# Last attention batch: value run of batch 14 placed behind score 15, ScalarE's copy of tile 7 three places forward, last values head by head

## The chip, the cores and the metric

The kernel runs on one core of a Trainium2 chip. The metric is the device time of one execution in microseconds (us); lower is better. One execution is also recorded by the hardware profiler, and its span (first to last instruction of the program) is a little shorter than its device time.

## The reference

Sixteen batches x[16, 512, 128] go through two layers. The first normalizes, projects and runs eight Euler steps of a graph equation. The second, the only one that this change touches, is an attention of 4 heads of 32 channels over the 512 nodes of each batch:

```python
qkv = h @ W
q, k, v = (qkv[0], qkv[1], qkv[2])
mask = jnp.where(adj == 0, -jnp.inf, 0.0)
scores = jnp.einsum('bhid,bhjd->bhij', q, k) / np.sqrt(HEAD_DIM) + mask
attn = jax.nn.softmax(scores, axis=-1)
out = jnp.einsum('bhij,bhjd->bhid', attn, v)
x = x + out.transpose(0, 2, 1, 3).reshape(Bn, Nn, OUT_DIM)
```

## The kernel before

Each engine has its own instruction stream, written out by hand, and they meet at semaphores. After a setup stage and the stage of the graph equation comes `attention_stage`, which handles batch after batch, `b` = 0 to 15. A batch has 16 tiles, n = 4 it + h: query block `it` (128 rows) of head h. For each tile:

- TensorE computes the score (`score`, L1659, 128x512) into one of three PSUM banks `ps_s`.
- VectorE adds the mask, takes the row maximum and writes to the ring `s_ring` (`masked_max`, L1645).
- ScalarE takes the exponential with the row sum (L1625).
- TensorE turns the tile in four transposes into one of four banks `ps_t` (`transposes`, L89 of the helper `turned`), LAG = 5 tiles behind the score.
- ScalarE or VectorE copies it to `p_t` in SBUF (L1611, L1673); `COPIER` says which engine, `COPY_AT` at which place in its stream. Tile 7 is ScalarE's, at place 15. `transposes(n)` waits for the copy of tile n - 4, whose bank it takes.

The values of a batch come one batch later: `PV_AT` puts 8 calls of the value product (L1764) behind score 8 and 8 behind score 14, with the four heads in turn for each key block j, and head hh in the array's columns 32 hh to 32 hh + 31 (`tile_position`). The 8 calls give the first and then the second two key blocks. ScalarE copies the result (L1621, at place 15), TensorE turns it back two batches later (`turn_out`, at place 3), VectorE divides by the row sums (`finish`, L1684), GpSimd adds the residual (L1596), SyncE's queue stores it (L1559).

Behind batch 15 each engine has a `tail`, as nothing is left to hide its steps. TensorE's: transposes of tile 11, `turn_out(14)`, transposes of tile 12, then `last_values`, which forms the values of batch 15 in two halves of 256 query rows (L1777, matmuls of 256 columns): half 0 for key blocks 0 and 1, transposes of tiles 13 to 15, half 0 for key blocks 2 and 3, half 1 whole. Then per half ScalarE's copy (L1635), two turns, VectorE's product and addition (L1715, L1720) and the store (L1577). Half 0 lies in bank `ps_s[0]`, half 1 in `ps_s[2]`. Half 0 needs tiles 0 to 7, half 1 tiles 8 to 15.

Of the kernel before, what the change touches and what calls it, by code (L numbers as in the profile page):

```python
# [31 lines left out]
ACT = mybir.ActivationFunctionType  # L32

B, N, D = 16, 512, 128
HEADS = 4
# [1400 lines left out]
def attention_stage(nc, ctx, sem, x1_dram, qk_dram, v_dram, out, keep):  # L1436
# [14 lines left out]
    for mine in (ACT_TILES, DVE_TILES):  # L1451
# [47 lines left out]
    last_pv, last_copy, last_turn, last_div, last_add, last_out = (  # L1499
        sem(n) for n in ("last_pv", "last_copy", "last_turn", "last_div", "last_add", "last_out"))  # L1500
    LAST_B, LAST_PAR = B - 1, (B - 1) % 2

    def run(eng, batch, tail, overlay=False):

# [13 lines left out]
    def started(b, ago):  # L1518

        return not (isinstance(b, int) and b < ago)  # L1520
# [87 lines left out]
    def scalar(act):  # L1608
        def copy(m, b, par):
            dst, src = copy_tile(act, m, b, par)  # L1610
            act.activation(dst, src, ACT.Copy).then_inc(t_act, 1)  # L1611

        def batch(b, par):
            for n in range(TILES):
                for m, back in tiles_before(n, ACT_TILES):
                    if started(b, back):
                        copy(m, b - back, (par + back) % 2)
                if n == OCOPY_AT and started(b, 1):
                    wait(act, pv_mm, CREDIT + b)
                    wait(act, o_mm, CREDIT + b - 1)  # L1620
                    act.activation(o_t[:, :], ps_o[:, :], ACT.Copy).then_inc(o_copy, 1)  # L1621
                wait(act, s_max, TILES * b + n + 1)
                if n == 0:
                    wait(act, rl_done, b - 1)
                act.activation(s_ring[:, n % RING, :], s_ring[:, n % RING, :], ACT.Exp,  # L1625
                               bias=low[:, n:n + 1], scale=-1.0, accum_out=lsum[par][:, n:n + 1]).then_inc(p_done, 1)

        def tail():
            for m in ACT_TILES:
                if COPY_AT[m] >= TILES:  # L1630
                    copy(m, LAST_B, LAST_PAR)
            wait(act, o_mm, CREDIT + LAST_B)
            for half in range(2):
                wait(act, last_pv, half + 1)
                act.activation(o_t[:, half * HALF:(half + 1) * HALF], ps_s[2 * half][:, 0:HALF], ACT.Copy).then_inc(last_copy, 1)  # L1635

        act.sem_inc(o_copy, CREDIT)
        run(act, batch, tail, overlay=True)
# [30 lines left out]
    def vector(dve):  # L1669

        def copy(m, b, par):
            dst, src = copy_tile(dve, m, b, par)
            dve.tensor_copy(dst, src).then_inc(t_dve, 1)  # L1673

        def recip(c, cp):
            wait(dve, p_done, TILES * (c + 1))
            wait(dve, o_div, CREDIT + c)
            dve.reciprocal(l_rec[:, :], lsum[cp][:, :]).then_inc(rl_done, 1)

        def finish(c, cp):  # L1680
            wait(dve, rl_done, c + 1)
            wait(dve, o_mm, CREDIT + c + 1)
            wait(dve, o_out[cp], CREDIT + parity_count(c, cp, 16) - 16)
            dve.tensor_tensor(o_n[cp][:, :].rearrange("p (a e) -> p a e", e=HD),  # L1684
                              ps_n[:, :].rearrange("p (a e) -> p a e", e=HD),
                              l_rec[:, :].rearrange("p (a o) -> p a o", o=1).to_broadcast([128, TILES, HD]),
                              ALU.mult).then_inc(o_div, 1)

        def batch(b, par):
            for n in range(TILES):  # L1690
                for m, back in tiles_before(n, DVE_TILES):
                    if started(b, back):
                        copy(m, b - back, (par + back) % 2)
                if n == RECIP_AT and started(b, 1):
                    recip(b - 1, 1 - par)
                if started(b, 1) or n >= EARLY_TILES:
                    masked_max(dve, n, b)
                if n == FIN_AT and started(b, 2):
                    finish(b - 2, par)

        def tail():
            late = [m for m in DVE_TILES if COPY_AT[m] >= TILES]
            for m in late[:-1]:
                copy(m, LAST_B, LAST_PAR)
            finish(B - 2, 0)
            copy(late[-1], LAST_B, LAST_PAR)
            recip(LAST_B, LAST_PAR)
            wait(dve, rl_done, B)
            wait(dve, o_out[LAST_PAR], CREDIT + 16 * (LAST_B // 2))
            wait(dve, x_in[LAST_PAR], 16 * (LAST_B // 2 + 1))  # L1710
            for half in range(2):
                cols = slice(half * HALF, (half + 1) * HALF)
                heads = TILES // 2
                wait(dve, last_turn, half + 1)
                dve.tensor_tensor(o_n[LAST_PAR][:, cols].rearrange("p (a e) -> p a e", e=HD),  # L1715
                                  last_bank[half][:, cols].rearrange("p (a e) -> p a e", e=HD),
                                  l_rec[:, half * heads:(half + 1) * heads].rearrange("p (a o) -> p a o", o=1).to_broadcast([128, heads, HD]),
                                  ALU.mult).then_inc(last_div, 1)
                wait(dve, last_div, half + 1)
                dve.tensor_tensor(o_n[LAST_PAR][:, cols], o_n[LAST_PAR][:, cols], x1[LAST_PAR][:, cols], ALU.add).then_inc(last_add, 1)  # L1720

        dve.sem_inc(o_div, CREDIT)
        run(dve, batch, tail, overlay=True)

    def tensor(pe):
# [13 lines left out]
        def turn_out(c):  # L1739
# [2 lines left out]
                mm = turned(pe, ps_n[:, t * 128:(t + 1) * 128], o_raw[:, t * 128:(t + 1) * 128], ident_r)  # L1742
            mm.then_inc(o_mm, 1)

        def batch(b, par):
            c, cp = b - 1, 1 - par
            for n in range(TILES):
# [3 lines left out]
                    transposes(n - LAG, b)  # L1751
                elif started(b, 1):
                    transposes(TILES + n - LAG, c)
                for k in range(*PV_RANGE[n]) if started(b, 1) else ():

                    j, hh = divmod(k, HEADS)
                    if k == 0:
                        wait(pe, *keep["bank_free"][S_BANKS + T_BANKS])
                        for m in (ACT_TILES[-1], DVE_TILES[-1]):
                            wait(pe, *copied(m, c))  # L1760
                        wait(pe, v_in[cp], parity_count(c, cp, 16))
                        wait(pe, o_div, CREDIT + c)
                    cols = slice(HD * hh, HD * (hh + 1))
                    mm = pe.matmul(ps_o[cols, :], v_sb[cp][:, j, cols], p_t[cp][:, hh, j, :],  # L1764
                                   start=(j == 0), stop=(j == T - 1), tile_position=(0, HD * hh))
                    if k == HEADS * T - 1:
                        mm.then_inc(pv_mm, 1)
                if n == OT_AT and started(b, 2):
                    turn_out(b - 2)

        def last_values(half, lo, hi):

            rows = slice(half * HALF, (half + 1) * HALF)
            for j in range(lo, hi):
                for hh in range(HEADS):
                    cols = slice(HD * hh, HD * (hh + 1))
                    mm = pe.matmul(ps_s[2 * half][cols, 0:HALF], v_sb[LAST_PAR][:, j, cols], p_t[LAST_PAR][:, hh, j, rows],  # L1777
                                   start=(j == 0), stop=(j == T - 1), tile_position=(0, HD * hh))
            if hi == T:
                mm.then_inc(last_pv, 1)  # L1780

        def tail():
            early = TILES // 2 - 1
            transposes(TILES - LAG, LAST_B)
            turn_out(B - 2)
            transposes(TILES - LAG + 1, LAST_B)
            for mine in (ACT_TILES, DVE_TILES):
                wait(pe, *copied(max(m for m in mine if m <= early), LAST_B))
            wait(pe, v_in[LAST_PAR], 16 * (LAST_B // 2 + 1))
            wait(pe, s_max, TILES * LAST_B + 13)  # L1790
            last_values(0, 0, T // 2)
            for n in range(TILES - LAG + 2, TILES):
                transposes(n, LAST_B)
            last_values(0, T // 2, T)
            for m in (ACT_TILES[-1], DVE_TILES[-1]):
                wait(pe, *copied(m, LAST_B))
            wait(pe, s_max, TILES * B)
            last_values(1, 0, T)
            for half in range(2):
                wait(pe, last_copy, half + 1)  # L1800
                if half:
                    wait(pe, o_div, CREDIT + LAST_B)
                for t in range(half * T // 2, (half + 1) * T // 2):
                    mm = turned(pe, last_bank[half][:, t * 128:(t + 1) * 128], o_raw[:, t * 128:(t + 1) * 128], ident_r)
                mm.then_inc(last_turn, 1)

        pe.sem_inc(pv_mm, CREDIT)
        pe.sem_inc(o_mm, CREDIT)
# [89 lines left out]
```

## Time and profile before

| | us |
|---|---|
| median of 3 runs | 638.56 (638.47 to 639.58) |
| profiled execution | 638.66 |
| its span | 636.9 |
| TensorE busy | 611.7 (96%) |
| VectorE busy | 455.8 (72%) |
| ScalarE busy | 411.3 (65%) |

PE is TensorE's matmuls, PEld its weight loads, DVE VectorE, ACT ScalarE, POOL GpSimd, SPq SyncE's DMA queue. Times of rows are us from the start of the span. The ends of matmuls are modelled: a matmul's record reaches past the start of the next one. L1777 is line 1777 of the kernel.

### The profile page before, as it was taken

The page shows a single profiled execution, that of the slowest core. Times are in us where ns is not written, and L with a number is a line of the kernel's source. Part 1 is how long each engine was busy: PE and PEld are TensorE (multiplying, and loading weights), DVE is VectorE, ACT ScalarE, POOL GpSimd, SP SyncE. Part 2 cuts the span into 40 slices and gives each one's busy share as a digit, 9 for nine tenths or more (in the row PEclk, how much of TensorE's full clock was granted, in tenths as well). Part 3 has the DMA queues.
Part 4 walks back from the last instruction along what each step waited for, and adds up shares of the span by engine and source line. Part 5 has one row for each costly group of instructions (what it writes and reads, how often), then busy time and mean ns, then how long its engine had stood idle before and what let it go on. Part 6 is the DMA issues. An engine that isn't in the chain of part 4 may idle for free.

```text
span 636.9 us, 12984 instructions
## 1 busy us (share of the span) xinstructions
PE 611.7 (96%) x3743; PEld 474.7 (75%) x3743; DVE 455.8 (72%) x1303; ACT 411.3 (65%) x987; POOL 128.3 (20%) x122
## 2 busy tenths in 40 slices
PE   8999999999999999999999898999999999999997
PEld 6688987899878998788997666666666666666664
DVE  6766453555545456363342699999999999999995
ACT  6344332523546225462132689999999999999995
POOL 6331253022520134301133500010000000000000
PEclk9999999999999999999999998999999999999999
DMA  3010200311444113340117899888888888888831
GB/s 120 18 51 16 67 18 1 116 33 34 166 149 149 32 33 117 140 160 12 34 59 240 172 356 344 182 192 184 189 184 185 185 185 184 184 187 184 187 94 41
DMA packets 48804, 82.58 MB, mean 130 GB/s; under 512 B 5120, under 2 KB 13952, under 8 KB 48640
## 3 DMA queue, kind: packets, MB, share of 16 engines
q1 hardware_dynamic: 48336, 82.07, 48.4%
q8 instruction: 18, 0.29, 0.2%
q14 instruction: 18, 0.15, 0.1%
q10 hardware_dynamic: 432, 0.07, 0.1%
HBM read 52.76 MB, written 29.36 MB: 129 GB/s over the span
## 4 chain that ended last, share of the span: by engine, by line
PE 59%; ACT 29%; issue 8%; DVE 2%; DMA 1%; ACTq 0%; DVEq 0%
ACT v L1625 19%; ACT p_t L1611 8%; PE ps_v L108 6%; PE ps_v L110 6%; PE ps_v L109 6%; PE ps_u L108 5%; PE ps_u L110 5%; PE ps_u L109 5%; PE ps_z L1300 5%; PE ps_z L1305 5%; PE ps_z L1301 4%; PE ps_p L567 3%; PE ps_k L89 1%; PE ps_t L89 1%; PE ps_s L1659 1%
## 5 line engine op out<-in xcount | busy, mean ns | idle before, releaser
L1625 ACT ACTIVATE v<-v,low 128x512 f32<-128x512 f32 x256 | 183.9, 732 | 0.2 <-DVE low L1645 0.2
L1645 DVE CUSTOM_DVE_ANT_0 v<-ps_s,pL 128x512 f32<-128x512 f32 x256 | 167.4, 682 | 4.8 <-issue 2.3
L89 PEld LDWEIGHTS ps_t<-ident,v_raw 128*128 128x128 f32 x1024 | 112.8, 141 | 44.0 <-ACT p_t L1611 10.5
L89 PE MATMUL ps_t<-ident,v_raw 128*128 128x128 f32 x1024 | 122.3, 243 | 13.1 <-ACT p_t L1611 10.9
L1659 PE MATMUL ps_s<-pL,pH 128*128 128x512 f32 x256 | 123.0, 481 | 2.6 <-DVE low L1645 1.3
L1673 DVE COPY p_t<-ps_t 128x512 f32<-128x512 f32 x128 | 87.9, 687 | 1.5 <-PE ps_t L89 1.5
L1611 ACT ACTIVATE p_t<-ps_t 128x512 f32<-128x512 f32 x128 | 76.3, 596 | 1.4 <-PE ps_t L89 1.2
L1659 PEld LDWEIGHTS ps_s<-pL,pH 128*128 128x128 f32 x256 | 48.2, 189 | 31.1 <-DVE low L1645 17.4
L1596 POOL TENSOR_TENSOR o_n<-o_n,x 128x512 f32<-128x512 f32 x15 | 19.4, 1291 | 251.9 <-DVE o_n L1684 251.9
L1133 DVE TENSOR_TENSOR ut<-ps_u,ut 128x512 fp32r<-128x512 f32 x44 | 30.4, 690 | 51.4 <-ACT ut L982 51.4
L108 PE MATMUL ps_v<-rH,ut 128*128 128x384 f32 x192 | 64.9, 338 | 0.0
L110 PE MATMUL ps_v<-rH,ut 128*128 128x384 f32 x192 | 64.5, 336 | 0.0
L109 PE MATMUL ps_v<-rL,ut 128*128 128x384 f32 x192 | 64.5, 336 | 0.0
L1764 PE MATMUL ps_o<-p_t,v_sb 128*32 128x512 f32 x480 | 57.7, 598 | 0.0
L1211 DVE TENSOR_TENSOR v<-ps_v,g 128x384 f32<-128x384 f32 x64 | 35.6, 556 | 26.1 <-PE ps_v L110 25.4
L982 ACT ACTIVATE ut<-ps_u 128x512 fp32r<-128x512 f32 x44 | 25.7, 592 | 44.0 <-PE ps_u L110 43.6
L1625 ACT ACTIVATION_READ_ACCUMULATOR v<-v,low 128x1 f32 x256 | 53.5, 209 | 0.0
L950 POOL TENSOR_TENSOR v_l<-v,v_h 128x512 fp32r<-128x512 f32 x16 | 20.8, 1298 | 154.7 <-ACT v_h L1089 154.7
L108 PE MATMUL ps_u<-pH,u_h 128*128 128x512 f32 x112 | 44.9, 401 | 0.0
L1089 ACT ACTIVATE v_h<-v 128x512 fp32r<-128x512 f32 x16 | 10.1, 632 | 53.8 <-DVE v L1211 53.8
L110 PE MATMUL ps_u<-pH,u_l 128*128 128x512 f32 x112 | 43.8, 391 | 0.0
L109 PE MATMUL ps_u<-pL,u_h 128*128 128x512 f32 x112 | 43.7, 390 | 0.0
(258 smaller groups left out, 1070.3 us busy)
## 6 DMA issues: line engine op xcount, KB each, us to landing
pH<-qk_dram SPq DMA_DIRECT2D x64, 256.0 KB, 6.8
pL<-qk_dram SPq DMA_DIRECT2D x64, 256.0 KB, 7.7
qk_dram<-qk SPq DMA_DIRECT2D x12, 512.0 KB, 3.3
x_ln<-in_x SPq DMA_DIRECT2D x16, 256.0 KB, 2.9
x_res<-in_x SPq DMA_DIRECT2D x16, 256.0 KB, 2.7
x_dram<-v SPq DMA_DIRECT2D x16, 256.0 KB, 3.1
v_sb<-v_dram SPq DMA_DIRECT2D x16, 256.0 KB, 9.4
x<-x_dram SPq DMA_DIRECT2D x16, 256.0 KB, 5.4
```

Of the source, the lines that this page charges most:

```text
L89: return pe.transpose(out.bitcast(F32R), raw, ident[:, :])
L108: eng.matmul(psum, lh, rh, start=(first and n == 0), stop=False)
L109: eng.matmul(psum, lh, rl, start=False, stop=False)
L110: mm = eng.matmul(psum, ll, rh, start=False, stop=(last and n == len(pairs) - 1))
L1211: dve.tensor_tensor(v[:, :, t, b, :], ps_v[t % 2][:, 0:3 * D].rearrange("p (j d) -> p j d", j=3), keep["g"][:, t, :].rearrange("p (j d) -> ...
L1300: pe.matmul(ps_z[t % 2][:, :], high[:, m, rows], src, start=(m == 0), stop=False)
L1611: act.activation(dst, src, ACT.Copy).then_inc(t_act, 1)
L1625: act.activation(s_ring[:, n % RING, :], s_ring[:, n % RING, :], ACT.Exp, bias=low[:, n:n + 1], scale=-1.0, accum_out=lsum[par][:, n:n + 1 ...
L1645: dve.tensor_tensor_reduce(s_ring[:, n % RING, :], ps_s[S_BANK[n]][:, :], mask[:, n // HEADS, :], -SCALE, 3.0e38, ALU.add, ALU.min, low[:, ...
L1659: pe.matmul(ps_s[S_BANK[n]][:, :], q_st[par][:, h, it * 128:(it + 1) * 128], k_st[par][:, h, :], start=True, stop=True).then_inc(s_mm, 1)
L1673: dve.tensor_copy(dst, src).then_inc(t_dve, 1)
L1764: mm = pe.matmul(ps_o[cols, :], v_sb[cp][:, j, cols], p_t[cp][:, hh, j, :], start=(j == 0), stop=(j == T - 1), tile_position=(0, HD * hh))
```

## The change

It touches the last batch alone. The loop over the batches before is as it was.

- TensorE: the second half of batch 14's value run moves from behind score 14 to behind score 15. In the tail the order is: transposes of tiles 11, 12, 13; half 0 for heads 0 and 1; transposes of 14 and 15; half 0 for heads 2 and 3; `turn_out(14)`; half 1 for heads 0 and 1; turns of half 0; half 1 for heads 2 and 3; turns of half 1. `last_values` now takes all four key blocks of one head and then the next head. In half 1 each head waits for its own tile of the last four.
- ScalarE: in batch 15 the copy of tile 7 goes from place 15 to place 12; the copy of batch 14's values goes from ahead of exponential 15 to behind the copy of tile 11 in the tail.
- VectorE: `finish(14)` goes behind the copy of tile 14 in the tail.

```diff
+    HELD_TILE, LAST_RUN = 7, max(PV_AT)
+
+    def is_last(b):
+        return isinstance(b, int) and b == LAST_B
...
+        def values_out(b):
+            wait(act, pv_mm, CREDIT + b)
+            wait(act, o_mm, CREDIT + b - 1)
+            act.activation(o_t[:, :], ps_o[:, :], ACT.Copy).then_inc(o_copy, 1)
+
         def batch(b, par):
+            ending = is_last(b)
             for n in range(TILES):
                 for m, back in tiles_before(n, ACT_TILES):
-                    if started(b, back):
+                    if started(b, back) and not (ending and m == HELD_TILE):
                         copy(m, b - back, (par + back) % 2)
-                if n == OCOPY_AT and started(b, 1):
-                    wait(act, pv_mm, CREDIT + b)
-                    wait(act, o_mm, CREDIT + b - 1)
-                    act.activation(o_t[:, :], ps_o[:, :], ACT.Copy).then_inc(o_copy, 1)
+                if ending and n == HELD_TILE + LAG:
+                    copy(HELD_TILE, b, par)
+                if n == OCOPY_AT and started(b, 1) and not ending:
+                    values_out(b)
...
         def tail():
-            for m in ACT_TILES:
-                if COPY_AT[m] >= TILES:
-                    copy(m, LAST_B, LAST_PAR)
+            late = [m for m in ACT_TILES if COPY_AT[m] >= TILES]
+            copy(late[0], LAST_B, LAST_PAR)
+            values_out(LAST_B)
+            for m in late[1:]:
+                copy(m, LAST_B, LAST_PAR)
...
-            for m in late[:-1]:
+            for m in late:
                 copy(m, LAST_B, LAST_PAR)
             finish(B - 2, 0)
-            copy(late[-1], LAST_B, LAST_PAR)
...
+        def pv_range(n, b):
+
+            if is_last(b) and n >= LAST_RUN:
+                return range(*PV_RANGE[LAST_RUN]) if n == TILES - 1 else ()
+            return range(*PV_RANGE[n])
+
...
-                for k in range(*PV_RANGE[n]) if started(b, 1) else ():
+                for k in pv_range(n, b) if started(b, 1) else ():
...
-        def last_values(half, lo, hi):
+        def last_values(half, heads):
 
             rows = slice(half * HALF, (half + 1) * HALF)
-            for j in range(lo, hi):
-                for hh in range(HEADS):
-                    cols = slice(HD * hh, HD * (hh + 1))
+            for hh in heads:
+                if half:
+                    wait(pe, *copied(TILES - HEADS + hh, LAST_B))
+                cols = slice(HD * hh, HD * (hh + 1))
+                for j in range(T):
                     mm = pe.matmul(ps_s[2 * half][cols, 0:HALF], v_sb[LAST_PAR][:, j, cols], p_t[LAST_PAR][:, hh, j, rows],
                                    start=(j == 0), stop=(j == T - 1), tile_position=(0, HD * hh))
-            if hi == T:
+            if heads[-1] == HEADS - 1:
                 mm.then_inc(last_pv, 1)
 
+        def last_turns(half):
+            wait(pe, last_copy, half + 1)
+            if half:
+                wait(pe, o_div, CREDIT + LAST_B)
+            for t in range(half * T // 2, (half + 1) * T // 2):
+                mm = turned(pe, last_bank[half][:, t * 128:(t + 1) * 128], o_raw[:, t * 128:(t + 1) * 128], ident_r)
+            mm.then_inc(last_turn, 1)
+
         def tail():
-            early = TILES // 2 - 1
-            transposes(TILES - LAG, LAST_B)
-            turn_out(B - 2)
-            transposes(TILES - LAG + 1, LAST_B)
+            for n in range(TILES - LAG, TILES - LAG + 3):
+                transposes(n, LAST_B)
             for mine in (ACT_TILES, DVE_TILES):
-                wait(pe, *copied(max(m for m in mine if m <= early), LAST_B))
+                wait(pe, *copied(max(m for m in mine if m < TILES // 2), LAST_B))
             wait(pe, v_in[LAST_PAR], 16 * (LAST_B // 2 + 1))
             wait(pe, s_max, TILES * LAST_B + 13)
-            last_values(0, 0, T // 2)
-            for n in range(TILES - LAG + 2, TILES):
+            last_values(0, (0, 1))
+            for n in range(TILES - LAG + 3, TILES):
                 transposes(n, LAST_B)
-            last_values(0, T // 2, T)
-            for m in (ACT_TILES[-1], DVE_TILES[-1]):
-                wait(pe, *copied(m, LAST_B))
+            last_values(0, (2, 3))
+            turn_out(B - 2)
             wait(pe, s_max, TILES * B)
-            last_values(1, 0, T)
-            for half in range(2):
-                wait(pe, last_copy, half + 1)
-                if half:
-                    wait(pe, o_div, CREDIT + LAST_B)
-                for t in range(half * T // 2, (half + 1) * T // 2):
-                    mm = turned(pe, last_bank[half][:, t * 128:(t + 1) * 128], o_raw[:, t * 128:(t + 1) * 128], ident_r)
-                mm.then_inc(last_turn, 1)
+            last_values(1, (0, 1))
+            last_turns(0)
+            last_values(1, (2, 3))
+            last_turns(1)
```

## Rows read from the trace of the kernel before

**Rows 1.** Page, part 1: busy us (share), instructions.
```profile
PE 611.7 (96%) x3743; PEld 474.7 (75%) x3743; DVE 455.8 (72%) x1303; ACT 411.3 (65%) x987; POOL 128.3 (20%) x122
```

**Rows 2.** Chain of waits, end: start us, us, what.
```profile
626.41 0.51 PE ps_t L89 x4
...
629.81 2.73 PE ps_s L1777 x48
```

**Rows 3.** Busy us of each engine in one stretch, clock (1.00 full).
```profile
627.61:632.47 4.86, 4.86 (x77) 2.93 (x77) 2.14 (x4) 1.91 (x4) 1.29 (x1) 1.00 0.16 57
```

**Rows 4.** Timeline, scores 14 and 15: start, us, instruction, [idle before <-releaser].
```profile
622.07 0.47 PE L1659 MATMUL ps_s<-pL,pH 128*128 128x512 f32 x1
...
622.86 1.92 PE L1764 MATMUL ps_o<-p_t,v_sb 128*32 128x512 f32 x16
...
623.40 0.09 DVE L1645 DVE_READ_ACCUMULATOR2_ANT low<- 128x1 f32 x1
...
624.71 0.50 PE L1659 MATMUL ps_s<-pL,pH 128*128 128x512 f32 x1
```

**Rows 5.** Timeline, end of batch 15's tiles.
```profile
625.43 0.69 DVE L1645 CUSTOM_DVE_ANT_0 v<-ps_s,pL 128x512 f32<-128x512 f32 x1
625.68 0.59 ACT L1611 ACTIVATE p_t<-ps_t 128x512 f32<-128x512 f32 x1
626.04 0.08 DVE L1645 DVE_READ_ACCUMULATOR2_ANT low<- 128x1 f32 x1
...
626.15 0.59 ACT L1621 ACTIVATE o_t<-ps_o 128x512 f32<-128x512 f32 x1
626.38 0.40 PEld L89 LDWEIGHTS ps_t<-ident,v_raw 128*128 128x128 f32 x4 [1.02 <-ACT v L1625]
...
626.63 0.73 ACT L1625 ACTIVATE v<-v,low 128x512 f32<-128x512 f32 x1
```

**Rows 6.** L1777 by line, then TensorE's timeline cut at 627.8 and uncut.
```profile
L1777 PE MATMUL ps_s<-p_t,v_sb x64: 379/379/403, 627.6 to 632.2; 128*32 128x256 f32 x64
...
627.61 0.42 PE L1777 MATMUL ps_s<-p_t,v_sb 128*32 128x256 f32 x4
...
627.85 0.13 PEld L1777 LDWEIGHTS ps_s<-p_t,v_sb 128*32 128x32 f32 x4
...
627.61 1.07 PE L1777 MATMUL ps_s<-p_t,v_sb 128*32 128x256 f32 x16
...
628.61 1.06 PEld L89 LDWEIGHTS ps_t<-ident,v_raw 128*128 128x128 f32 x12 [0.41 <-issue]
...
629.74 2.80 PE L1777 MATMUL ps_s<-p_t,v_sb 128*32 128x256 f32 x48
```

**Rows 7.** TensorE's timeline in the setup stage, cut at 14.7 and at 15.0.
```profile
14.57 0.38 PE L542 MATMUL ps_c<-q_pow 128*128 128x256 f32 x1
...
14.57 0.59 PE L542 MATMUL ps_c<-q_pow 128*128 128x256 f32 x2
```

**Rows 8.** Timeline behind the last value run.
```profile
632.47 0.37 PE L89 MATMUL ps_s<-ident,o_t_raw 128*128 128x128 f32 x2
...
632.97 0.43 DVE L1715 TENSOR_TENSOR o_n<-ps_s,l_rec 128x256 f32<-128x256 f32 x1 [2.60 <-PE ps_s L89]
633.04 0.22 PEld L89 LDWEIGHTS ps_o<-ident,o_t_raw 128*128 128x128 f32 x2 [0.35 <-ACT o_t L1635]
...
633.43 0.42 DVE L1720 TENSOR_TENSOR o_n<-o_n,x 128x256 f32<-128x256 f32 x1
633.78 0.42 DVE L1715 TENSOR_TENSOR o_n<-ps_o,l_rec 128x256 f32<-128x256 f32 x1
```

**Rows 9.** GpSimd in the timeline; DMA issues from 628: xcount, KB, us to landing.
```profile
629.09 1.29 POOL L1596 TENSOR_TENSOR o_n<-o_n,x 128x512 f32<-128x512 f32 x1 [10.96 <-DVE o_n L1684]
...
out_x<-o_n SPq DMA_DIRECT2D x1, 256.0 KB, 2.0
out_x<-o_n SPq DMA_DIRECT2D x2, 128.0 KB, 1.7
```

## The prediction

> **What bounds the kernel now.** I read the busy table first: TensorE is busy nearly all the span [rows 1]. That share is an average, and the change touches only the last batch (15) and what follows it, so the place to read is the end of the chain of waits. Up to about 626.3 us this chain runs over ScalarE's exponentials and copies; from 626.41 it is TensorE's own work, piece after piece with no wait between, until the last value run ends at 629.81 + 2.73 = 632.54 [rows 2]. In that stretch the clock is at its full level of 2.4 GHz and TensorE is busy for 4.86 of 4.86 us [rows 3]. So at the end TensorE is the bound: what is added to its work there comes out one for one, and a wait that is taken off ahead of it helps only by what TensorE then starts earlier.
>
> **Moved value run, batch 14 (second half).** Before: score 14 at 622.07, transposes of tile 9, value run at 622.86, score 15 at 624.71 [rows 4]. After, score 15 comes straight behind the transposes of tile 9, but it writes the bank of tile 13 and waits for that tile's maximum, whose last piece starts at 623.40 and takes 0.09 [rows 4]. I take the score at 623.55. From a score to the start of the value run behind its transposes it is 622.86 - 622.07 = 0.79, and from the run to the next full-width instruction 624.71 - 622.86 = 1.85. So the run starts at 624.34 and the transposes of tile 11 can start at 626.19. Before they started at 626.38, after a wait for the copy of tile 7 (625.68 + 0.59 = 626.27) [rows 4, 5]. Gain 0.19. Nothing is queued behind score 15 that loses by it: no score comes after 15, and its maximum on VectorE starts at 625.43 in either case [rows 5].
>
> **ScalarE.** Moving the copy of tile 7 and the output copy of batch 14 past the exponential of tile 15 is a shift inside a full queue: the copy was at 625.68, the output copy at 626.15, exponential 15 at 626.63 [rows 5]. A pitch of 0.47 goes with each: exponentials 12 to 14 come 0.47 later, 15 comes 0.47 earlier (626.16; its maximum is ready at 626.04 + 0.08 = 626.12 [rows 5]), the copy of tile 11 at 626.87 instead of 627.34. The transposes of tile 11 then wait no more for the copy of tile 7. Copies 13 and 15 wait for their transposes on TensorE as before. On the path: nothing beyond the 0.19 above. VectorE's finish of batch 14 goes behind its copy of tile 14; it is 0.6 of work, and VectorE waits 2.60 us for the first turns of the output [rows 8]: nothing. GpSimd's addition (1.29) and the store of batch 14 (256 KB, lands in 2.0 us) [rows 9] follow that finish. By the sum below it is issued at 632.3 + 0.5 + 0.6 + 1.3 = 634.7, and lands 1.6 ahead of the last store's issue (about 633.78 + 0.45 + 0.43 + 3.6 = 638.3 [rows 8]): nothing. Without longer runs it would lie beside the last stores; the bound for that is 0 to 0.3, the difference between the two kinds of store in rows 9 (2.0 and 1.7).
>
> **Head-by-head value runs: the dear part.** A call of the matrix product on plain float32 makes two matmuls: 32 calls in the last value runs, 64 records [rows 6]. Without column groups such a pair runs one after the other: the first starts at 14.57, the pair ends 0.59 later and one takes 0.38, so the second starts 0.21 behind the first; 256 columns, 0.215 each [rows 7]. In the value runs each call uses 32 columns of the array, head hh those from 32 hh. Old order: heads 0, 1, 2, 3 for key block 0, then all four for block 1, and so on. What this gives [rows 6]: the first four matmuls span 0.42 us from 627.61 and one takes 0.38 to 0.40, so four start together; all sixteen span 1.07, so three more steps of four follow in 0.65, 0.216 apart, the same as the pitch of single matmuls above: **all four column groups stream at once**, each at the rate of the untiled pair. A pair has to run one after the other within its group, so each group works ahead of the program order: the third call starts while the second matmul of the first call is still parked.
>
> The new order gives one head all its 4 key blocks (8 matmuls in the same group, which can only follow one another) and then the next head. Each of the 4 runs holds two heads, so at the best two groups work. A run from its first weight load to the next full-width instruction takes 628.61 - 627.61 = 1.00 with 4 steps [rows 6], so 1.00 + 4 x 0.215 = 1.86 with 8 steps. That is the floor. What lies above it depends on how far TensorE looks ahead. At 627.85 four more weight loads start together [rows 6]; for the fourth to start, the first three groups have each let stand a matmul, a load and a matmul of older program order. So three instructions parked per group are shown. With just that, head 1 starts when head 0 is in its sixth step: 5 + 8 = 13 steps, 1.00 + 9 x 0.215 = 2.94 a run. No row shows whether TensorE looks 13 instructions past a blocked head, which the 1.86 needs. I take 1.86: at the start of a step about ten older instructions, over all groups, stand parked while younger ones start, which is nearer to thirteen than a limit of three per group would suggest. The other end stays in the range.
>
> **The sum.** Other terms: three tiles of transposes take 629.74 - 628.61 = 1.13 from the first load to the value run behind them. The 12 loads span 1.06 and 2 loads 0.22, so the pitch is 0.84 / 10 = 0.084; the last starts 11 x 0.084 = 0.92 in, and 0.21 is left for the switch to the run [rows 6, 8]. Two tiles then cost 7 x 0.084 + 0.21 = 0.80, the four turns of batch 14 0.46, the two turns of a half 0.29. Of the last run only the time to its last start counts: 0.67 with 4 steps (1.07, less 0.38 for one and 0.02 for the spread of a quartet), 0.67 + 4 x 0.215 = 1.53 with 8.
> Tiles 11 to 13: 626.19 + 1.13 = 627.32. Run half 0, heads 0 and 1: + 1.86 = 629.18. Tiles 14, 15: 629.98. Heads 2 and 3: 631.84. Turn of batch 14: 632.30. Half 1, heads 0 and 1: 634.16. Turns of half 0: 634.45. Heads 2 and 3, last start: 635.98. Before, the last run ended at 629.74 + 2.80 = 632.54 [rows 6], so its last step started 0.38 + 0.02 ahead, at 632.14. So + 3.84.
> **What follows.** Before, the second half's product on VectorE (633.78) stood behind the first half's addition (633.43), though its turns ran at 633.04; the first half's product came 0.50 behind its turns (632.47 to 632.97) [rows 8]. Now the first half is long done, so the second can start at 633.04 + 0.50 = 633.54 in the old count: - 0.24.
> Total + 3.60. The profiled execution took 638.66 with a span of 636.9; the median is 638.56, 0.1 less. 638.66 + 3.60 = 642.3.
>
> **A rule weighed.** The rows show four groups streaming at once, each ahead of older instructions of another [rows 6]. The Trainium skill, "TensorE: Matmul & The Clock Gate", Part 3, says that matmuls start and end in strict program order and only weight loads are pulled ahead. By that rule the new order would be fully serial, 649.1 (rival 2); the trace speaks against it, as in strict order the second matmul of a pair would hold up the next head and no four could start together. "TensorEngine Tiling (Array Packing)", Key Properties, says that different tiles can load and multiply in parallel; the trace agrees (0.216 for four).
>
> **The rivals.**
> 1. Short look-ahead. TensorE parks about three instructions per group, so 13 steps a run. 627.32 + 2.94 + 0.80 + 2.94 + 0.46 + 2.94 + 0.29 + 2.61 = 640.32, + 8.18 - 0.24: **646.6**. For it: parked instructions beyond three a group are nowhere seen. Against: some ten are parked over the groups together.
> 2. No overlap between heads at all: 16 steps, 3.58 a run, the last start at 627.32 + 3 x 3.58 + 1.55 + 3.25 = 642.86, + 10.72 - 0.24: **649.1**. For it: no row has two matmuls of one head's later key blocks waiting while another head runs. Against: the quartets, in which the third call passes the first call's second matmul [rows 6].
> 3. Not slower: a lone group streams faster than in the quartet, because the 0.216 is shared bandwidth and not the array's own rate. If one 32-column group alone took half or less and both heads of a run overlapped, a run would cost 1.00 as before; the sum is 627.32 + 3 x 1.00 + 1.55 + 0.67 = 632.54, + 0.40 - 0.24: **638.8**, no change (1.55 is 0.80 + 0.46 + 0.29, as above). It decides from the point at which a step of a two-head run takes 0.11 instead of 0.215. Against: the untiled pair, with the whole array, takes 0.215 a matmul too [rows 7]. For it: no row shows a 32-column group alone.
> 4. Faster. The same, but the four runs at 0.6 each instead of 1.00, as each has only half of the calls' heads to fill and drain: 638.8 - 4 x 0.4 = **637.2**. Nothing in the rows gives 0.6; TensorE has no slack in this stretch in which longer runs could hide [rows 3].
>
> **How the numbers follow.** Look-ahead over the whole run, 642.3: 0.45. Short look-ahead, 646.6 (anything between counts here): 0.34. Serial: 0.08. Rival 3, within 0.2%: 0.08. Rival 4: 0.05. The range takes the first two: from 641.5 (0.8 of slips in the start of score 15 and the switches) to 647.0. A measurement of this kernel tells 0.2% from no change. Slower: 0.87.
>
> **What would show it.** In the changed kernel's profile: score 15 at 623.5 to 623.6 and transposes of tile 11 at about 626.2 (moved run right); the last-value line still 64 matmuls but spread over about 1.5 us or more a run, in twos of one start, 0.215 apart (two groups), or singles for 5 steps, then twos, then singles (short look-ahead), or singles throughout (serial); TensorE from 626.2 to the last turns without a wait; exponential 15 at 626.2; the last product 0.5 behind its turns. Wrong it would be if the runs stay at about 1.0 us each, or if the chain's end goes over ScalarE or VectorE.

## The result and the profile after

The changed kernel takes 645.72 us (645.48 to 647.0, 5 runs) against 639.48 (638.47 to 640.1, 5 runs, with those shown ahead among them): ratio 1.011, 95% interval 1.0099 to 1.012, which is 7.0 us slower (6.2 between the two medians). The forecast had slower at 0.87 and the time inside its range, but its likeliest case, 642.3, has little over half of the loss.

| us | before | after |
|---|---|---|
| profiled execution's span | 636.9 | 645.2 |
| start of score 9, batch 15 | 618.79 | 620.16 |
| from there to the end of the span | 18.08 | 25.05 |
| TensorE busy | 611.7 | 619.2 |

Of the 8.3 us between the spans, 1.37 lie ahead of score 9, in work that both kernels share; in the runs below, whose kernels are all alike up to there, that start lies anywhere from 618.55 to 620.07. The comparison of the traces is therefore made **from the start of score 9 to the end of the span**, and the rest, 6.97 us, agrees with the ratio.

The chain of waits of the changed kernel, its end (columns: start us, us, what). Lines have moved: L1671 is the score, L1781 the value run of batch 14, L1657 the maximum, and L1796 the matmul line of `last_values`; rows 2 are its counterpart.
```profile
623.95 0.05 DVEq L76
624.00 0.17 issue
624.17 0.08 DVE low L1657
624.25 0.60 DVE v L1657
...
624.91 0.50 PE ps_s L1671
625.42 0.30 PE ps_t L89 x4
625.72 1.85 PE ps_o L1781 x16
627.57 1.15 PE ps_t L89 x12
628.72 2.74 PE ps_s L1796 x16
631.46 0.80 PE ps_t L89 x8
632.26 2.74 PE ps_s L1796 x16
635.00 0.46 PE ps_o L89 x4
635.46 2.74 PE ps_s L1796 x16
638.20 0.30 PE ps_s L89 x2
638.50 2.75 PE ps_s L1796 x16
```
The 64 matmuls of the last values take 3 x 2.74 + 2.75 = 10.97 us, where they took 1.00 + 2.73 [rows 2, 6]. All the other pieces are as forecast to 0.02: 1.15 for three tiles, 0.80, 0.46, 0.30. Above them stands a wait that the kernel before did not have on its chain: score 15 (L1671) behind VectorE's maximum of tile 13. The granted clock is 1.00 from 623.0 to 641.7, as in rows 3, so the clock has no part in it.

Why a run takes 2.74 is in TensorE's timeline of the first one, cut at 629.50 and at 629.56, and in its weight loads, up to 629.53 and then from 629.5 to 629.6:
```profile
628.65 1.05 PE L1796 MATMUL ps_s<-p_t,v_sb 128*32 128x256 f32 x4
...
628.65 1.30 PE L1796 MATMUL ps_s<-p_t,v_sb 128*32 128x256 f32 x6
...
628.65 0.79 PEld L1796 LDWEIGHTS ps_s<-p_t,v_sb 128*32 128x32 f32 x5
...
629.54 0.14 PEld L1796 LDWEIGHTS ps_s<-p_t,v_sb 128*32 128x32 f32 x3
```
Four matmuls in 1.05 us are four steps of one at a time, 0.216 apart. The fifth and sixth matmul start together at 629.54: head 0's fifth, and head 1's first. The three loads there are head 0's sixth and head 1's first two. At that moment head 0 has started 5 of its 8 matmuls and 6 of its 8 loads; **five of its instructions are parked**, and only now does head 1 get in. One step earlier, with four matmuls and five loads started, seven were parked and head 1 was held back. At each step a matmul and the next load leave the queue together (both at 629.54 here), so the trace does not tell whether six would have fitted. So a run has 4 + 8 = 12 steps: 1.00 + 8 x 0.216 = 2.73. A lone group has the same pitch, 0.216, as four together, which ends rival 3 and rival 4.

### The profile page after: what moved, and what is told of

Same layout as the page of the kernel before. It is cut to its first block, busy times and chain, and to the rows that moved or that the text cites. A ratio compares the mean times of both kernels' runs of the same rounds, so it can differ in the third digit from the quotient of the medians.

```text
span 645.2 us, 12984 instructions
## 1 busy us (share of the span) xinstructions
PE 619.2 (96%) x3743; PEld 478.4 (74%) x3743; DVE 455.8 (71%) x1303; ACT 411.6 (64%) x987; POOL 128.2 (20%) x122
## 4 chain that ended last, share of the span: by engine, by line
PE 61%; ACT 27%; issue 8%; DVE 2%; DMA 1%; ACTq 0%; DVEq 0%
ACT v L1635 18%; ACT p_t L1615 8%; PE ps_v L108 6%; PE ps_v L110 6%; PE ps_v L109 6%; PE ps_u L108 5%; PE ps_u L110 5%; PE ps_u L109 5%; PE ps_z L1300 5%; PE ps_z L1305 5%; PE ps_z L1301 4%; PE ps_p L567 3%; PE ps_s L1796 2%; PE ps_t L89 2%; PE ps_s L1671 1%
## 5 line engine op out<-in xcount | busy, mean ns | idle before, releaser
L1657 DVE CUSTOM_DVE_ANT_0 v<-ps_s,pL 128x512 f32<-128x512 f32 x256 | 167.3, 681 | 5.9 <-PE ps_s L1671 2.7
L1671 PE MATMUL ps_s<-pL,pH 128*128 128x512 f32 x256 | 122.7, 480 | 3.0 <-DVE low L1657 1.7
L1671 PEld LDWEIGHTS ps_s<-pL,pH 128*128 128x128 f32 x256 | 48.2, 188 | 30.8 <-DVE low L1657 17.9
L1781 PE MATMUL ps_o<-p_t,v_sb 128*32 128x512 f32 x480 | 57.7, 598 | 0.0
```

The costliest lines, as they stand in the source:

```text
L1657: dve.tensor_tensor_reduce(s_ring[:, n % RING, :], ps_s[S_BANK[n]][:, :], mask[:, n // HEADS, :], -SCALE, 3.0e38, ALU.add, ALU.min, low[:, ...
L1671: pe.matmul(ps_s[S_BANK[n]][:, :], q_st[par][:, h, it * 128:(it + 1) * 128], k_st[par][:, h, :], start=True, stop=True).then_inc(s_mm, 1)
```

## The experiments

The theory after the result (Q): each column group has a queue of its own, in order, that holds about five instructions; TensorE hands instructions out in program order until one finds its group's queue full. The rivals: W, one common limit over all groups; S, strict order; O, that other parts of the change cost the time. The last four columns of the table are us from the start of score 9, read from each run's trace.

| kernel | ratio to before (95%) | score 15 | tile 11 | last value start | end of span |
|---|---|---|---|---|---|
| before | | 5.92 | 7.62 | 13.37 | 18.08 |
| changed | 1.011 (1.0099 to 1.012) | 4.75 | 7.34 | 20.70 | 25.05 |
| e1 pairs in turn | 1.0059 (1.0036 to 1.0083) | 4.74 | 7.32 | 17.12 | 21.48 |
| e2 two blocks | 1.0000 (0.9991 to 1.001) | 5.92 | 7.64 | 13.46 | 18.17 |
| e3 half 1 by head | 1.0042 (1.0028 to 1.0056) | 5.91 | 7.63 | 16.04 | 20.74 |
| e5 three blocks | 1.0018 (1.0008 to 1.0028) | 5.91 | 7.63 | 14.75 | 19.46 |
| e4 four in turn | 0.9994 (0.9985 to 1.0004) | 4.75 | 7.32 | 13.53 | 18.24 |
| e6 tile 7 back | 1.0006 (0.9996 to 1.0016) | 4.74 | 7.63 | 13.81 | 18.52 |
| e7 run back | 0.9989 (0.998 to 0.9998) | 5.89 | 6.53 | 12.71 | 17.42 |
| e10 changed, run back | 1.0085 (1.0067 to 1.0103) | 5.92 | 6.55 | 19.89 | 24.24 |
| e8 one piece | 0.9992 (0.9981 to 1.0003) | 4.75 | 7.33 | 12.95 | 17.65 |
| e9 run back, filled | 0.9988 (0.9979 to 0.9997) | 5.91 | 6.53 | 12.73 | 17.43 |
| e11 half 0 around | 0.9979 (0.997 to 0.9988) | 5.90 | 6.54 | 12.20 | 16.91 |

### The order of the heads

**e1**, the changed kernel with the two heads of a run in turn:
```diff
-            for hh in heads:
-                cols = slice(HD * hh, HD * (hh + 1))
-                for j in range(T):
+            for j in range(T):
+                for hh in heads:
+                    cols = slice(HD * hh, HD * (hh + 1))
```


> The changed kernel, but in each last value run the two heads take turns at every key block. Theory Q (each column group of 32 columns has a short in-order queue of its own, about five instructions deep, and nothing else limits the overlap): a run falls from 12 steps of 0.216 us to 8, so 4 x 4 x 0.216 = 3.5 us less than the changed kernel, which leaves it 3.4 us above the kernel before. Rival O (the other parts of the change cost the time, not the order of the heads): no difference to the changed kernel, 7 us above before. Rival S (strict program order of all matmuls): 7 us above before, as each pair of passes still holds up the other head.

The chain of e1 has the runs at 1.85:
```profile
627.55 1.85 PE ps_s L1797 x16
629.40 0.81 PE ps_t L89 x8
630.21 1.85 PE ps_s L1797 x16
```
3.57 us less than the changed kernel and 3.40 above the one before. This is the floor of 1.86 that the forecast took for the change itself. The 7 us priced for strict order was too much: head 1's first matmul could start beside head 0's second, nine steps a run and not sixteen, an estimate of 2.07 us; 1.85 is eight. Half of the loss is the overlap lost between two heads, the other half that only two of four groups have work.

**e2**, the kernel before with two key blocks of a head before the next:
```diff
-            for j in range(lo, hi):
-                for hh in range(HEADS):
+            order = [(j, hh) for two in range(lo, hi, 2) for hh in range(HEADS) for j in (two, two + 1)]
+            for j, hh in order:
...
```


> The kernel before, but in the last value runs each head takes two key blocks in a row (four matmuls of one column group) before the next head. Theory Q: with one matmul streaming and one weight set loaded, a matmul and two pairs are parked, just five instructions, so all four groups still start together: the same time as before, within 0.3 us. Rival W (one limit of about ten parked instructions over all groups together, which is as much as the trace before showed): heads 3 and 4 start late, some 1 to 3.4 us above before. Rival S (strict order): the 16 steps become more than 50, over 7 us above before.

No difference (0.09 us in the trace). Four matmuls of a group in a row leave five instructions behind the first, three groups together fifteen; all four groups still start within the first step, here cut at 628.1 (one matmul takes 0.40):
```profile
627.92 0.44 PE L1778 MATMUL ps_s<-p_t,v_sb 128*32 128x256 f32 x4
```
A common limit of about ten (W) and strict order (S) both fall here.

**e3**, the kernel before with half 1 head by head over all four heads:
```diff
+            if half:
+                order = [(j, hh) for hh in range(HEADS) for j in range(lo, hi)]
...
```


> The kernel before, but half 1 of the last values goes head by head over all four heads; half 0 keeps its order. Theory Q: each head starts four steps behind the one before, 4 + 4 + 4 + 8 = 20 steps instead of 8, 12 x 0.216 = 2.6 us above before. Rival W (a common limit): the same start for head 2, then later ones, up to 32 steps: 2.6 to 5.2 us above. Rival D (deep look-ahead, my forecast): 8 steps, no difference.

**e5**, the same with three blocks and then one:
```diff
+                order = [(j, hh) for blocks in ((0, 1, 2), (3,)) for hh in range(HEADS) for j in blocks]
...
```


> The kernel before, but in half 1 of the last values each head takes key blocks 0 to 2 in a row (six matmuls) and the last block in turn. Theory Q with a depth of five parked instructions: six matmuls leave nine behind the first, so each head starts two steps behind the one before (2, 4, 6), and the seventh step of head 0 cannot be handed out before head 3 has room, at step 8: 14 steps instead of 8, 6 x 0.216 = 1.3 us above the kernel before. With a depth of four: three steps behind each, about 17 steps, 1.9 us above. Rival F (the penalty is a fixed one for each change of head): four heads and four short turns, at least as much as with whole heads, 2.6 us.

TensorE's timeline of the second part of half 0 and half 1 together (48 matmuls, 2.80 before [rows 6]; here L1781 is the line of `last_values`), e3 first and then e5:
```profile
629.96 5.46 PE L1781 MATMUL ps_s<-p_t,v_sb 128*32 128x256 f32 x48
```
```profile
630.49 4.16 PE L1781 MATMUL ps_s<-p_t,v_sb 128*32 128x256 f32 x48
```
2.66 and 1.36 more, which is 12.3 and 6.3 steps of 0.216: the 20 and 14 steps of the queue of five. A depth of four would have cost e5 1.9 us and a fixed price for a change of head 2.6, so both are out. With e2 (five fit) and the changed kernel (seven do not) the depth is bounded from both sides: five or six, which give the same steps in all of these orders.

### The other parts of the change

**e4**, e1 with all four heads in turn and each half in one piece:
```diff
-            last_values(0, (0, 1))
+            last_values(0, (0, 1, 2, 3))
             for n in range(TILES - LAG + 3, TILES):
                 transposes(n, LAST_B)
-            last_values(0, (2, 3))
             turn_out(B - 2)
             wait(pe, s_max, TILES * B)
-            last_values(1, (0, 1))
+            last_values(1, (0, 1, 2, 3))
             last_turns(0)
-            last_values(1, (2, 3))
             last_turns(1)
```


> The changed kernel with everything but its head order: all four heads take turns, each half in one piece (half 0 behind the transposes of tile 13, half 1 behind the turn of batch 14, both turns of the output at the end). Theory Q: the order of the heads is all of the loss; last start of a value step about 0.4 us ahead of the kernel before, so 0.2 to 0.6 us below it. Rival O (the moved value run, the copies or the late finish of batch 14 cost time): above the kernel before by over 0.5 us.

No difference to the kernel before that can be measured, and 0.16 us more in the trace, where I had expected less. So the head order with its four short runs is the loss as a whole (6.81 of 6.97), and the rest nets to 0.16. What it nets is told by two waits of e4 on TensorE (who waited <- for whom: us in total, times, longest):
```profile
PE ps_s L1671 <- DVE low L1657: 0.6, 1, 0.6
PE ps_s L1797 <- ACT p_t L1615: 0.4, 1, 0.4
```
The first is score 15 waiting for the maximum of tile 13, the second half 1 waiting for the copy of tile 15.

**e6**, e4 with the copy of tile 7 back at its old place:
```diff
-                    if started(b, back) and not (ending and m == HELD_TILE):
+                    if started(b, back):
...
-                if ending and n == HELD_TILE + LAG:
-                    copy(HELD_TILE, b, par)
```


> The changed kernel with all four heads in turn, with the copy of tile 7 back at place 15 of ScalarE. It tells what that move gives alone. Theory: the transposes of tile 11 wait for the copy again and start 0.2 to 0.3 us later, all of it on the path: 0.2 to 0.3 us above the kernel with four heads in turn. If the move gives nothing (the late score 15 sets the start anyway): no difference.

The transposes of tile 11 start at 7.63 again, as before the change, and the end comes 0.28 later. Ahead of them in e6's chain stands the copy of tile 7:
```profile
625.74 0.49 ACT p_t L1615
626.23 0.14 issue
626.37 1.19 PE ps_t L89 x12
```
The ratio alone (1.0006 against 0.9994, the intervals overlap) would not have told it; the trace does.

**e7**, e4 with the value run back behind score 14, and **e10**, the changed kernel with the same edit:
```diff
-                return range(*PV_RANGE[LAST_RUN]) if n == TILES - 1 else ()
+                return range(*PV_RANGE[n])
```


> The changed kernel with all four heads in turn, with the second half of batch 14's value run back behind score 14. Theory: behind score 14 the run covers the wait of score 15 for the maximum of tile 13 (0.6 us of idle TensorE in the changed kernel), and the wait that made the move look useful, for the copy of tile 7, is gone anyway: 0.6 to 0.9 us below the kernel with four heads in turn, about 0.8 us (0.12%) below the kernel before. If the run's new place is right (it keeps TensorE busy while ScalarE catches up): 0.2 us or more above the kernel with four heads in turn.

> The changed kernel, head by head as it is, with only the second half of batch 14's value run put back behind score 14. Theory: the moved run costs the changed kernel 0.8 us, as in the kernel with four heads in turn, since TensorE stands idle for the maximum of tile 13 instead: 0.7 to 0.9 us below the changed kernel, 6.2 above the kernel before. If the run's place matters only where the heads take turns: no difference to the changed kernel, 7.0 above before.

0.82 us less than e4 and 0.81 less than the changed kernel; e7 is 0.66 below the kernel before. The chain of e7 goes from the value run over score 15 to the transposes with nothing between (see 624.00 to 624.91 of the changed kernel above for the wait that is gone):
```profile
623.88 1.85 PE ps_o L1781 x16
625.73 0.43 PE ps_s L1671
626.16 1.31 PE ps_t L89 x16
```
Tile 11 starts at 6.53 instead of 7.32: with its bank freed early by the copy of tile 7, nothing holds it.

### A better tail

**e8**, e4 with all transposes and the turn of batch 14 first, then both halves in one piece:
```diff
-            for n in range(TILES - LAG, TILES - LAG + 3):
+            for n in range(TILES - LAG, TILES):
                 transposes(n, LAST_B)
+            turn_out(B - 2)
...
             last_values(0, (0, 1, 2, 3))
-            for n in range(TILES - LAG + 3, TILES):
-                transposes(n, LAST_B)
-            turn_out(B - 2)
```


> The changed kernel with four heads in turn, with all five tiles' transposes and the turn of batch 14 first and then both halves of the values in one piece. One switch to the column groups less (about 0.5 us with its return), and the wait of half 1 for the copy of tile 15 (0.4 us) is covered by half 0: 0.4 to 0.6 us below the kernel with four heads in turn. If the turn of batch 14 waits for ScalarE instead: no gain.

0.59 less than e4, inside the forecast, and still not told from the kernel before by its interval. The terms were not as priced: e4's wait for the copy of tile 15 was 0.44 and is gone, which leaves 0.15 for the switch, for which 0.5 was expected.

**e9**, e7 with tile 14 ahead of half 0's first part, tile 15 and the turn between its parts (`last_values` again takes a range of key blocks):
```diff
-            for n in range(TILES - LAG, TILES - LAG + 3):
+            for n in range(TILES - LAG, TILES - 1):
                 transposes(n, LAST_B)
...
-            last_values(0, (0, 1, 2, 3))
-            for n in range(TILES - LAG + 3, TILES):
-                transposes(n, LAST_B)
+            last_values(0, (0, 1, 2, 3), 0, T // 2)
+            transposes(TILES - 1, LAST_B)
             turn_out(B - 2)
+            last_values(0, (0, 1, 2, 3), T // 2, T)
             wait(pe, s_max, TILES * B)
-            last_values(1, (0, 1, 2, 3))
+            last_values(1, (0, 1, 2, 3), 0, T)
```


> The value run back behind score 14, four heads in turn, and the tail of TensorE in the order: transposes of tiles 11 to 14, half 0 for key blocks 0 and 1, tile 15, turn of batch 14, then half 0 for blocks 2 and 3 and half 1 in one piece. Theory: half 0's second part covers the wait for the copy of tile 15 (0.4 us of idle TensorE in the kernel with the run back), 0.2 to 0.3 us below that kernel, some 0.9 us (0.15%) below the kernel before. If tile 15 or the turn now waits for ScalarE: no gain over that kernel.

A miss: 17.43 against e7's 17.42. The wait moved. Its chain ahead of the first values:
```profile
625.19 0.69 DVE v L1657
...
625.89 0.61 DVE p_t L1685
626.50 0.14 issue
626.64 0.50 PE ps_t L89 x4
627.13 1.00 PE ps_s L1797 x16
```
Tile 14's bank is freed by VectorE's copy of tile 10, which comes behind the maximum of tile 15. The values of half 0, which need neither, stood behind it.

**e11**, e9 with tile 14 behind half 0's first part:
```diff
-            for n in range(TILES - LAG, TILES - 1):
+            for n in range(TILES - LAG, TILES - 2):
                 transposes(n, LAST_B)
...
             last_values(0, (0, 1, 2, 3), 0, T // 2)
+            transposes(TILES - 2, LAST_B)
             transposes(TILES - 1, LAST_B)
             turn_out(B - 2)
             last_values(0, (0, 1, 2, 3), T // 2, T)
             wait(pe, s_max, TILES * B)
             last_values(1, (0, 1, 2, 3), 0, T)
```


> As the kernel with the run back and half 0 split, but only tiles 11 to 13 ahead of half 0's first part, and tiles 14, 15 and the turn of batch 14 between its parts. Theory: in that kernel the transposes of tile 14 stood ahead of the values and waited for VectorE's copy of tile 10; now the first values start 0.9 us earlier, and half 0's second part covers the wait for the copy of tile 15. Last start of a value step 12.2 us behind the start of score 9 (12.7 in both kernels with the run back, 13.4 before), 0.5 us below them, 1.2 us (0.19%) below the kernel before. If ScalarE's copy of tile 15 still holds half 1: no gain over them.

Its chain has no wait on TensorE from the value run of batch 14 to the turns:
```profile
623.12 1.85 PE ps_o L1781 x16
624.97 0.43 PE ps_s L1671
625.40 1.31 PE ps_t L89 x16
626.71 1.00 PE ps_s L1797 x16
627.71 0.80 PE ps_t L89 x8
628.51 0.34 PE ps_o L89 x4
628.85 2.73 PE ps_s L1797 x48
```
The last start is at 12.20 as forecast; 1.17 us less than before in the trace, and a ratio of 0.9979 (0.997 to 0.9988): 637.68 us against 639.06, the fastest kernel here, 0.2% below the one before with an interval well clear of one (those of e7 and e9 end just below one).

## Why the prediction was right and wrong

- **What bounds the end: right.** It is TensorE, with no wait from the transposes of tile 11 to the last value step; the lengthened runs came out one for one.
- **Two groups at best, a floor of 1.86: right as a floor.** e1 shows it (1.85).
- **"I take 1.86": wrong, the step that failed.** The term was to be 1.86 a run and measures 2.74: 3 x 0.88 + 4 x 0.216 = 3.50 us in all. 3.60 + 3.50 = 7.10 against 6.97. The reason given, that some ten instructions stand parked over all groups, took a number that belongs to three queues together for a sign that one queue is deep. Rival 1 had the mechanism, with 13 steps for 12: it counted the three parked instructions that the trace showed as the depth, where five fit. Both bounds stood in the range, and the time lies in it by the end that was kept for rival 1, not by the working that was chosen.
- **The moved value run, "gain 0.19": wrong in what it was put down to.** Tile 11 does start 0.28 earlier (7.34 for 7.62), but e6 shows that without the moved copy of tile 7 it does not, and e7 and e10 that the run's new place costs 0.8. Score 15 was forecast at 623.55, 4.76 behind score 9 (measured 4.75), so the wait for tile 13's maximum was in the working; what was missed is that the old place of the run covered just that wait.
- **ScalarE, VectorE and the store: right.** None of the pieces moved there is on the chain. Exponential 15 starts at 627.52 in the changed kernel's timeline, 7.36 behind score 9, for the 626.16 - 618.79 = 7.37 forecast.
- **The end, - 0.24: mis-sized.** From the last start to the end of the span it is 4.35 for 4.71, - 0.36.
- **Strict order** (the rule of the Trainium skill, "TensorE: Matmul & The Clock Gate", Part 3, that was weighed): the trace disagrees. Head 1's first matmul starts at 629.54 ahead of three matmuls of head 0 that are older in the program, and e2 would have been 7 us above before.

## What to carry to other kernels

Matmuls that use different column groups overlap only as far as each group's short queue lets the program order run ahead: keep to the groups in turn, at most four matmuls (here two plain float32 calls) of one group in a row (six cost time here), and have as many groups in turn as the array holds. Before moving a piece of work away from where it seems to cause a wait, look for the wait that it covers in its old place. A part of a change that is worth 0.3 us of 640 is not seen in the times, but is in the trace, if both are counted from the same instruction shortly ahead.

## What the runs showed of the hardware

The depth: a column group takes five parked instructions beside the one that streams and the set of weights that is loaded, and with seven parked the groups that come later in the program are held back (changed kernel 12 steps a run, e3 20, e5 14, e2 none lost). No order tried here parks just six, so the depth is five or six. A step of a lone group of 32 columns takes 0.216 us for 256 float32 columns, the same as with all four groups, and the same as the whole array takes for a matmul [rows 7]. The waits between heads in half 1 cost nothing: its runs take 2.74 and 2.75, as those of half 0 without them. Whether the depth is the same for groups of rows, or for other data types, was not tried.
